# Q/K in four PSUM banks, attention on 64x64 tiles, taps through the scores' banks, opening reordered

**Trace summary.** How to read it: one execution, slowest core, us unless ns; L and a number is a source line. 1 busy time by engine, 2 the same in 40 slices (tenths; PEclk the granted TensorE clock), 3 DMA queues, 4 the chain that set the end, 5 groups by cost and what they waited for, 6 DMA issues and landing times.

```text
span 580.1 us, 21190 instructions; the slowest of 8 cores (576.3 to 580.1 us)
## 1 busy us (share of the span) xinstructions
PE 513.1 (88%) x9557; PEld 396.0 (68%) x9557; DVE 404.3 (70%) x731; ACT 338.2 (58%) x593; POOL 209.6 (36%) x195
## 2 busy tenths in 40 slices
PE   0798888877998999998998999999998999998894
PEld 0566666656975777676975776677975767777872
DVE  8877666664489667765489667676489666774595
ACT  1768888885452667765442667665452666753431
POOL 9333333333064433443064433353054433431031
PEclk9989999998899999999999999999999999999999
DMA  7342464222000677433000578324000562223007
GB/s 189 72 126 58 109 156 129 58 58 58 5 1 1 180 212 213 125 88 85 3 1 1 177 215 230 109 63 106 6 3 0 172 207 73 58 60 84 2 1 221
DMA packets 44041, 53.88 MB, mean 93 GB/s; under 512 B 5680, under 2 KB 37424, under 8 KB 43952
## 3 DMA queue, kind: packets, MB, share of 16 engines
q1 hardware_dynamic: 43952, 52.53, 33.1%
HBM read 13.99 MB, written 12.85 MB: 46 GB/s over the span
## 4 chain that ended last, share of the span: by engine, by line
PE 48%; DVE 27%; ACT 8%; DMA 7%; POOL 4%; issue 3%; SPq 3%; POOLq 0%; DVEq 0%
PE ps L481 14%; PE ps L499 10%; DMA PT<-pt 7%; PE ps L579 6%; DVE xb L962 6%; PE ps L620 4%; POOL Pn L413 4%; PE ps L517 3%; PE ps L540 3%; DVE Pn L914 3%; PE ps L555 3%; DVE O L947 3%; DVE mx L912 3%; ACT xf L713 3%; PE ps L598 2%
## 5 line engine op out<-in xcount | busy, mean ns | idle before, releaser
L481 PE MATMUL ps<-xn,wqk 128*128 128x392 f16 x768 | 142.8, 334 | 0.6 <-DVE k L871 0.3
L413 POOL TENSOR_TENSOR Pn<-Pn,rs 128x392 f32<-128x392 f32 x64 | 55.4, 868 | 227.2 <-DVE rs L923 227.2
L481 PEld LDWEIGHTS ps<-xn,wqk 128*128 128x128 f16 x768 | 70.0, 96 | 54.0 <-issue 2.8
L499 PE MATMUL ps<-wv,xn 128*64 128x128 f16 x3072 | 98.2, 220 | 3.4 <-issue 3.4
L499 PEld LDWEIGHTS ps<-wv,xn 128*64 128x64 f16 x3072 | 88.1, 110 | 16.1 <-issue 15.0
L421 POOL TENSOR_TENSOR xc<-O,xc 128x392 f16<-128x392 f32 x47 | 43.4, 936 | 119.5 <-ACT xc L767 119.5
L713 ACT ACTIVATE xf<-xb,bna 128x392 f32<-128x392 f32 x64 | 69.4, 1094 | 9.0 <-DVE bna L867 8.8
L620 PE MATMUL ps<-xc,wp 128*128 128x392 f16 x384 | 68.9, 329 | 6.3 <-DVE xb L962 5.8
L733 ACT ACTIVATE vc<-ps 128x512 f16<-128x512 f32 x64 | 38.3, 599 | 52.8 <-PE ps L499 44.4
L555 PE MATMUL ps<-PT,vc 128*64 128x98 f16 x1536 | 53.9, 226 | 11.4 <-DMA PT<-pt 8.7
L555 PEld LDWEIGHTS ps<-PT,vc 128*64 128x64 f16 x1536 | 50.4, 154 | 15.3 <-DMA PT<-pt 10.3
(11 more groups left out here) (73 smaller groups left out, 714.7 us busy)
## 6 DMA issues: line engine op xcount, KB each, us to landing
kd<-k SPq DMA_DIRECT2D x64, 196.0 KB, 3.3
PT<-pt SPq DMA_DIRECT2D x64, 196.0 KB, 3.6
xb<-in_x SPq DMA_DIRECT2D x24, 392.0 KB, 6.3
out_x<-xb SPq DMA_DIRECT2D x24, 392.0 KB, 4.8
out_x<-xb SPq DMA_DIRECT2D x2, 980.0 KB, 5.9
xb<-in_x SPq DMA_DIRECT2D x2, 784.0 KB, 8.6
xb<-in_x SPq DMA_DIRECT2D x2, 588.0 KB, 6.8
out_x<-xb SPq DMA_DIRECT2D x2, 588.0 KB, 4.4
```

Source lines behind the costliest of these rows:

```text
L413: nc.gpsimd.tensor_tensor(Pw[:, b], Pw[:, b], rs[:, b].unsqueeze(2).broadcast_to([P, N2, T]), ALU.mult).then_inc(p_ready, 1)
L481: m = nc.tensor.matmul(tokens(ps[:, QKB + g % 2, 0:ROW]), wqk[:, u, kc, h * P:(h + 1) * P], xn[:, v, r % 2, kc, :, 0:T], start=(n == 0 and ...
L499: m = nc.tensor.matmul(ps[DH * e:DH * (e + 1), VB + b, j % WB * CP:(j % WB + 1) * CP], xn[:, u, r % 2, kc, j], wv[:, v, kc, e], start=(n = ...
```

**Old kernel.**

| what | value |
|---|---|
| time, median of 2 runs | 581.45 us (581.37 to 581.54) |
| the profiled execution's own time | 581.91 us |
| its span (slowest of 8 cores) | 580.1 us (cores 576.3 to 580.1) |
| TensorE matmul busy | 513.1 us (88%) |
| VectorE, ScalarE, GpSimd busy | 404.3, 338.2, 209.6 us |
| mean granted TensorE clock | 0.986 to 0.996 over the cores |
| chain of waits, by engine | PE 48%, DVE 27%, ACT 8%, DMA 7%, POOL 4% |

**Reference program.**

```python
x = (x - bn_mean) * g + bn_beta                      # x: (32, 256, 56, 56), g = gamma / sqrt(var + eps)
xw = x.reshape(...)                                  # 64 windows of 7x7 (dilated by 8) per image
qk = jnp.einsum('oc,bchw->bohw', w_qk, xw)           # 4 heads of 64
v = jnp.einsum('oc,bchw->bohw', w_v, xw)
attn = jax.nn.softmax(jnp.einsum('bnqd,bnkd->bnqk', q, k) * scale, axis=-1)
x_spa = jnp.einsum('bnqk,bnkd->bnqd', attn, vh)      # attention inside each window of 49 tokens
c3, c5, c7 = (_depthwise(v, w) for w in (w_conv3, w_conv5, w_conv7))
xc = x_spa * attn_w + c3 * c3_w + c5 * c5_w + c7 * c7_w + v
return shortcut + jnp.einsum('oc,bchw->bohw', w_proj, x)   # x: xc put back into the image
```

**Patch.** P's transposes are no longer spread by a DMA: attention multiplies the two windows of a pair apart, each on a 64x64 quarter of the array, in 96 matmuls of 49 columns a row where 48 of 98 stood, into two banks that now belong to a pair's first and second window. Q and K use four banks (QKB and VB), V takes QKB after Q/K's first two groups are read. TensorE's order within a row becomes Q/K, P's transposes, V, scores, attention, the attention now one row behind. The taps pass through the scores' banks, their low half is always read by VectorE, and none is built in row 0 or 1. In the opening, GpSimd clears `taps` after the batch-norm constants are there and in smaller pieces, VectorE uses tensor-by-tensor forms, ScalarE calls Exp once early, the two halves of the taps' merging are split, and DMAs are reordered.

```diff
+    QUARTERS = ((0, 0), (1, 1), (0, 1), (1, 0))
...
-        CONVB = (SB, VB, QKB, SB, VB, OB, SB, QKB)
+        CONVB = (QKB, SB, VB, QKB, SB, VB, OB, SB)
...
         def qk_parts(u, g):
-            src = ps[:, QKB + g % 2, 0:ROW]
+            src = ps[:, (QKB, QKB + 1, VB, VB + 1)[g], 0:ROW]
             h = QK_ORDER[g]
             return (q[:, u, h, 0:ROW] if h < KC else k[:, u, h - KC]), src
...
+            bank = (VB if r == N1 else QKB) + b
...
+        TAPS_BY_ROW = (0, 0, 0, 3, 5, 7, 9, 11, TAP_GROUPS)
...
-        CONV_BEFORE = 2
+        CONV_BEFORE, CONV_BEFORE_LAST = 2, 3
...
-            for dst, src in ((w7, conv7), (w5, conv5), (w3, conv3), (cw[:], conv_w), (aw[:], attn_w)):
-                sp.dma_start(dst, src).then_inc(loads, 16)
             sp.dma_start(w_in[:, NQ:NQ + NV], w_v_t).then_inc(wv_loaded, 16)
             for kc in range(KC):
                 sp.dma_start(rows_of(xb[:, 0, kc], 1, 4), rows_of(x_v[0][:, kc], 1, 4)).then_inc(x_second, 16)
+            for dst, src in ((w7, conv7), (w5, conv5), (w3, conv3), (cw[:], conv_w), (aw[:], attn_w)):
+                sp.dma_start(dst, src).then_inc(loads, 16)
             sp.dma_start(w_in[:, NQ + NV:], w_proj_t).then_inc(wp_loaded, 16)
+            for kc in range(KC):
+                sp.dma_start(rows_of(xb[:, 0, kc], 4, N1), rows_of(x_v[0][:, kc], 4, N1)).then_inc(x_loaded, 16)
...
                     sp.dma_start(kd_rows[p, :, :, e], k[p]).then_inc(k_spread, 16)
-            def spread_p(i, r):
-                if i == 0 and r == 0:
-                    sp.wait_ge(pads_zero, 6)
-                sp.wait_ge(pt_lo, i * R2 + 2 * (r + 1))
-                for e in range(2):
-                    p = slice(DH * e, DH * (e + 1))
-                    sp.dma_start(PT_rows[p, :, e], pt[p]).then_inc(p_spread, 16)
             spread_k(0, 0)
-            for kc in range(KC):
-                sp.dma_start(rows_of(xb[:, 0, kc], 4, N1), rows_of(x_v[0][:, kc], 4, N1)).then_inc(x_loaded, 16)
             half = PIECES // 2
...
             m.then_inc(shift_drawn, 1)
-            nc.gpsimd.memset(taps_f32[:, DVE_CLEARS + ACT_CLEARS:], 0.0).then_inc(taps_zero, 1)
+            pool.wait_ge(bn_ready, 1)
+            for lo in range(DVE_CLEARS + ACT_CLEARS, TAP_WORDS, CLEAR):
+                m = nc.gpsimd.memset(taps_f32[:, lo:min(lo + CLEAR, TAP_WORDS)], 0.0)
+            m.then_inc(taps_zero, 1)
...
@@ -443,8 +433,9 @@
             def transpose_weff():
                 pe.wait_ge(weff_ready, 1)
+                pe.wait_ge(s_read, 2)
                 for ob in range(KC):
...
@@ -456,14 +447,12 @@
                     pe.wait_ge(taps_hi, g)
                     pe.wait_ge(taps_lo, g)
-                if r:
-                    pe.wait_ge(pt_lo, 2 * r)
+                pe.wait_ge(s_read, 2 * r)
                 for k in range(g * WB, min(g * WB + WB, T)):
...
@@ -472,31 +461,37 @@
             def project_qk(i, r, groups):
                 pe.wait_ge(xn_lo, i * R1 + r + 1)
                 for g in groups:
-                    if r or g >= 2:
-                        pe.wait_ge(qk_lo, i * R4 + 4 * r + g - 1)
+                    if r and g < 2:
+                        pe.wait_ge(v_lo, i * R2 + 2 * (r - 1) + g + 1)
+                    elif r == 1:
+                        pe.wait_ge(res_done, (i + 1) * R2)
+                    if r and g >= 2:
+                        pe.wait_ge(qk_lo, i * R4 + 4 * (r - 1) + g + 1)
                     h = QK_ORDER[g]
                     for n, (u, v) in enumerate(PASSES):
                         for kc in range(KC):
-                            m = nc.tensor.matmul(tokens(ps[:, QKB + g % 2, 0:ROW]), wqk[:, u, kc, h * P:(h + 1) * P],
+                            m = nc.tensor.matmul(tokens(qk_parts(0, g)[1]), wqk[:, u, kc, h * P:(h + 1) * P],
                                                  xn[:, v, r % 2, kc, :, 0:T], start=(n == 0 and kc == 0),
                                                  stop=(n == NP - 1 and kc == KC - 1))
                     m.then_inc(qk_done, 1)
             def project_v(i, r, b):
+                pe.wait_ge(xn_lo, i * R1 + r + 1)
                 if r == N1:
                     pe.wait_ge((conv_read, conv_read_b)[b], i * CSTEPS + LAST_V + 1)
-                elif r:
-                    pe.wait_ge(v_lo, i * R2 + 2 * (r - 1) + b + 1)
-                    if r == 1:
-                        pe.wait_ge(res_done, (i + 1) * R2)
+                else:
+                    pe.wait_ge(qk_lo, i * R4 + 4 * r + b + 1)
+                bank = (VB if r == N1 else QKB) + b
...
+                if i == 0 and r < N1:
+                    pe.wait_ge(taps_hi, TAPS_BY_ROW[r + 1])
+                    pe.wait_ge(taps_lo, TAPS_BY_ROW[r + 1])
...
@@ -543,17 +541,17 @@
             def attend(i, r):
-                pe.wait_ge(p_spread, (i * R1 + r + 1) * 2 * 16)
-                if i == 0:
-                    pe.wait_ge(taps_hi, TAPS_BY_ROW[min(r + 2, N1)])
-                    pe.wait_ge(taps_lo, TAPS_BY_ROW[min(r + 2, N1)])
+                pe.wait_ge(pt_lo, i * R2 + 2 * (r + 1))
+                pe.wait_ge(v_lo, i * R2 + 2 * (r + 1))
                 for j in range(N2):
                     for n, (u, v) in enumerate(PASSES):
-                        for ob in range(KC):
-                            to = ps[DH * ob:DH * (ob + 1), OB + j // WB, j % WB * T2:(j % WB + 1) * T2]
-                            m = nc.tensor.matmul(tokens(to), v_head(u, r * N2 + j, ob),
-                                                 PT[:, v, :, j // 2, ob, j % 2], start=(n == 0), stop=(n == NP - 1))
+                        for e, ob in QUARTERS:
+                            rows = slice(DH * e, DH * (e + 1))
+                            at = (j // 2 % 2 * KC + ob) * T2 + j % 2 * T
+                            m = nc.tensor.matmul(ps[DH * ob:DH * (ob + 1), OB + e, j * T:(j + 1) * T],
+                                                 v_head(u, r * N2 + j, ob)[rows],
+                                                 pt[rows, v, j // WB, at:at + T],
+                                                 start=(n == 0), stop=(n == NP - 1))
                 m.then_inc(pv_done, 1)
...
             pe.wait_ge(weights_lo, 1)
-            for e in range(2):
-                project_v(0, 0, e)
-            transpose_weff()
+            for b in range(2):
+                project_v(0, 0, b)
             all_scores(0, 0)
-            for g in TAPS_IN_ROW[0]:
-                build_taps(0, g)
             for i in range(B):
                 ahead = i + 1 < B
                 for r in range(1, N1 + 1):
                     taps_here = TAPS_IN_ROW[r] if i == 0 and r < N1 else ()
-                    early = v_early(i, r)
-                    if r >= 2 and not early:
-                        attend(i, r - 2)
+                    before = 0 if r < N1 else CONV_BEFORE if ahead else CONV_BEFORE_LAST
                     if r < N1 or ahead:
                         project_qk(i, r, (0, 1))
-                    if r >= 2 and early:
-                        attend(i, r - 2)
-                    for e in early:
-                        project_v(i, r, e)
-                    transpose_p(i, r - 1)
-                    if r < N1 and not early:
-                        project_v(i, r, 0)
+                    for g in taps_here[0:1]:
+                        build_taps(r, g)
                     if r < N1 or ahead:
                         project_qk(i, r, (2, 3))
-                    for g in taps_here[0:1]:
+                    else:
+                        convolve(i, range(before))
+                    transpose_p(i, r - 1)
+                    if i == 0 and r == 1:
+                        transpose_weff()
+                    for g in taps_here[1:]:
                         build_taps(r, g)
                     if r < N1:
-                        if 1 not in early:
-                            project_v(i, r, 1)
-                        for g in taps_here[1:]:
-                            build_taps(r, g)
+                        for b in range(2):
+                            project_v(i, r, b)
                         all_scores(i, r)
-                before = CONV_BEFORE if ahead else CONV_BEFORE + 1
-                convolve(i, range(before))
-                attend(i, N1 - 1)
+                    elif ahead:
+                        convolve(i, range(before))
+                    attend(i, r - 1)
                 convolve(i, range(before, CSTEPS))
                 if ahead:
                     project_v(i, N1, 0)
...
+            nc.scalar.activation(warm[:], zero[:], ACT.Exp)
...
                 for e in range(2):
-                    nc.scalar.mul(O[:, e, r].rearrange("p (b j q) -> p b j q", b=2, j=WB),
-                                  ps[:, OB:OB + 2, 0:WB * T2].rearrange("p b (j e q) -> p e b j q", e=2, q=T)[:, e],
-                                  aw[:, e:e + 1]).then_inc(o_read, 1)
```

(129 more changed lines are left out.)

32 lines of the change are left out of this document (12 added, 20 removed).

**Effect.** Run time went up by 4.3%.

| | before | after |
|---|---|---|
| time, median | 582.94 us (10 runs) | 608.72 us (11 runs, 604.02 to 616.22) |
| ratio, 95% interval | | 1.0427 [1.0386, 1.0469] |
| the profiled execution's own time | 581.91 us | 604.39 us |
| its span | 580.1 us | 602.6 us |
| TensorE matmul busy | 513.1 us | 522.7 us |

The median before is of more runs than the one in the table ahead of the prediction. The span grew by 22.5 us: 9.6 us of it is more matmul time, 12.9 us more idle time of TensorE.

What follows compares the result with a forecast made beforehand. The prediction took TensorE to bound the kernel in steady state, with idle time in the opening, first image and last output part. From 581.5 us, 28 us saved and 17 us added gave about 570 us; it predicted 569 us, 80% range 548 to 592.

Steps and rivals of the forecast that it cites:

- TensorE bounds the kernel: Steady state, second image's rows: TensorE busy 77.15 of 79.60 us, so a row costs its matmuls and removed waits pay almost nothing.
- The sum: Whole kernel: 581.5 us less 28 us taken away plus 17 us added, about 570 us.
- 28 us saved and 17 us added: Saved: opening 7.5 and about 3, first image about 8, attention's wait and tail's order 9 us; added: attention's matmuls, 17 us.
- 18.5 us had been counted: Opening and first image: 7.5 us from clearing, about 3 us from half the taps' merging, about 8 us from the taps.
- The opening gives 7.5 us back: Opening: with GpSimd's clearing of the taps put after the constants, normalisation and first projection stop waiting, 7.5 us back.
- 8 us in the first image from the taps: First image: taps leave the banks of the transposes and ScalarE's share of them shrinks, saving about 8 us.
- 9 us from the spread's wait: Attention: its wait for the spread, 8.7 us in all with 1.9 us for the taps, goes; with the tail's order 9 us.
- Attention costs 17 us more, at 23 ns a matmul: Attention: 3,072 matmuls at 23 ns, 71 us, where 1,536 took 53.9 us; 17 us more, all on the path.
- The strongest way to the other side, 607 us, by weight loads that stay at 35 ns: Attention: strided weight loads of V keep 35 ns each, 108 us, 54 us more; slower by over 2% had chance 0.16.

**Why the prediction was wrong, and where the time went.**

**The cause.** The change made two choices of order, and together they cost 48.9 us: with attention moved from the end of the row to behind the next row's first two Q/K groups, and ScalarE's normalisation moved behind the copies of P's transposes, the changed kernel took 559.8 us, 4.1% less than before (ratio 0.959 [0.955, 0.963]), where as written it took 608.7 us, 4.3% more (1.043 [1.039, 1.047]). All the rest of the change was in both. The choices were to put the whole of attention, now twice as many matmuls, right behind V and the scores, and to put half of ScalarE's normalisation of a later row ahead of its reads of Q, where the kernel before had it behind all reads of the row's Q, K and V. What they did:

- *Short matmuls in a row outran the instruction stream.* V, scores and attention are 480 instructions of TensorE (240 matmuls and their loads) in 5.7 us. Before, the longest such run was 288 (half of V, scores, attention), as the other half of V stood between the Q/K groups; attention stood behind the scores then too, but with half the matmuls. Attention stopped in its middle 15 times, for 0.2 to 3.3 us, in five rows of the second image at every 512th instruction, and went on 1.3 to 1.6 us after a 16 KB block of instructions had landed; 20.7 us in all, where the kernel before had none in attention and three in V, 3.4 us. The Trainium skill, "Runtime: NRT & Kernel Launch", section "Instruction fetch mechanics", says that the instruction memory is refilled in blocks of 256 instructions by a DMA queue of its own and that the cost of crossing a block is mostly hidden; the packets here are of that size, and the cost is not hidden. With most loads and stores cut to 8 columns in 784 those stops fell to 7.5 us, with attention moved behind two Q/K groups to 2.1 us, both with the same instructions in number.
- *The clock fell behind the stops.* Where attention had stopped for 1.56 us or more in the second image's rows, the next 24 Q/K matmuls took 5.7 to 6.5 us at a granted 1.2 GHz in part, against 4.25 us at 2.4 GHz. Q/K cost 154.9 us instead of 142.8 us, and 145.2 us with both moves.
- *The side engines closed a loop of 12.47 us a row.* ScalarE normalised a later row ahead of reading Q, and had to wait there for GpSimd's split, which stands behind GpSimd's scaling of P, which follows the softmax, which VectorE did behind its reads of P's transposes and of V, which stood behind q. No matmul is in this loop, so no saving of TensorE could shorten it. With the stops nearly gone but the order of ScalarE kept, the kernel took 590.7 us and rows stayed at 12.47 us; with only ScalarE's order mended it took 595.4 us, since stops at block ends then filled part of the room (30.4 us in all, against 25.5 us as written and 7.7 us with both moves); with both, rows took 10.9 us.

**Point by point.**

- *"TensorE bounds the kernel", so that a row costs what its matmuls cost.* This is the step that failed. It was read from a trace in which TensorE was busy 77.15 of 79.60 us, and it held for the old order only. In the new one it was busy 81.94 of 95 us. The sum had terms for matmuls and for waits taken away, and none for waits that the reordering makes. It forecast 28 us saved and 17 us added; the attention matmuls added 1.9 us, so all the rest came to 24 us more instead of 28 us less. With attention and the normalisation both moved the kernel took 23.1 us less than before, near to what the sum's savings less 1.9 us would give, but not from the parts that it named: 9.6 us of it came ahead of the second image's rows, where 18.5 us had been counted. That the totals are near is in part luck.
- *The opening gives 7.5 us back, as the 8.69 us operation of VectorE waits for GpSimd's clearing.* Right as far as it went: the first projection started at 10.46 us, not 18.87 us, 8.4 us earlier. The lead then went, as the times show at which TensorE started a piece of work (us):

  | | before | changed | with both moves |
  |---|---|---|---|
  | first projection | 18.87 | 10.46 | 11.23 |
  | scores, row 0 of the first image | 29.36 | 24.61 | 26.18 |
  | scores, row 1 | 41.25 | 36.32 | 38.45 |
  | scores, row 2 | 55.22 | 56.15 | 56.58 |
  | scores, row 7 | 128.26 | 132.40 | 124.97 |
  | Q/K, row 0 of the second image | 186.46 | 184.10 | 176.82 |

  5.1 us went in the first scores' wait for K's first spread; with the loads that stood ahead of that spread put behind it, this wait vanished, yet the time, 605.6 us, is not apart from 608.7 us. The rest went in row 2, where TensorE waited 5.07 us for VectorE's reads of the taps, and V's 96 matmuls behind that wait took 4.79 us instead of 2.87 us; the chain of waits ahead of it runs, as in the loop of the side engines, from the softmax over GpSimd's two steps and ScalarE's normalisation to q. With both moves the lead was gone by row 2 as well, so the 9.6 us by which that kernel was ahead at the second image are not the opening's; they came behind row 2. Whether the opening's gain can be kept is not shown.
- *8 us in the first image from the taps.* It did not come: in 45 to 110 us TensorE was idle for 12.9 us, against 10.9 us, at a clock of 0.92. ScalarE got the air that was forecast (45.13 us busy instead of 56.52), and TensorE waited for VectorE's reads of the taps (9.0 us ahead of the scores, besides the 5.07 us ahead of a group of taps), and for the blocks.
- *9 us from the spread's wait.* The wait of 8.7 us for that DMA is gone, and 20.7 us of another kind stand in its place. With the old form of attention in the new order the wait was 61.0 us, and the kernel took 645.2 us.
- *Attention costs 17 us more, at 23 ns a matmul.* Mis-sized: 18.2 ns, 55.8 us in all, 1.9 us more. The miss was to the good, by 15 us. The Trainium skill, "TensorEngine Tiling (Array Packing)", section "Instruction Overhead", gives about 60 cycles of overhead a matmul, which at 2.4 GHz and one matmul behind the other would be an estimated 25 ns and 77 us here; the trace has less, 18.2 ns, and decides: many of its matmuls start 3 to 10 ns behind the one before, so matmuls on different quarters overlap.
- *The strongest way to the other side, 607 us, by weight loads that stay at 35 ns.* The time came out as that rival had it by luck and not by its mechanism: the loads were not the limit, and the 54 us that it added to attention were 1.9 us.

**What to carry to other kernels.**

Before reordering, write down for every engine what stands ahead of what, and follow the loop through the engines that are not the bottleneck: an operation put ahead of a read that TensorE needs can close a loop that no matmul shows, and the chain of waits gives its period (12.47 us here). Spread runs of short matmuls with long ones between them, above all while bulk transfers run; idle time marked "issue" was the instruction stream here where it came a multiple of 256 instructions apart, just behind a block's landing; the "issue" ahead of the scores was a wait for a DMA. Tell the two apart before adding them up. When two limits stand close together, mend both before judging either: the moves here gave 18.0 and 13.3 us alone, and 48.9 us together.

**What the runs showed of the hardware that I had not expected.**

- 96 matmuls of 49 columns on 64x64 quarters, each with its own 64-column weights, took 1.64 us, 17 ns each; 48 of 98 columns on column halves took 1.67 us.
- A block of 16 KB of instructions took 0.9 to 1.7 us from its packet's start to its end, and in all 22 stops of the changed kernel at a block's end TensorE went on 1.3 to 1.6 us after that. The kernel before stopped so three times, at 77.00, 91.83 and 355.48 us, 1.3 to 1.4 us after a block.
- While GpSimd cleared `taps` (6.26 to 14.68 us after the change), VectorE's tensor-by-tensor operations on 392 columns took 0.57 us, as they do elsewhere; the tensor-by-scalar one on two elements had taken 8.69 us beside such a clearing before. The clearing was also cut into 13 pieces, and no run tells which of the two changes freed VectorE.
